# Routed experts' down projection: blocks of 128 and 48 gated columns, five matmuls for each tile

## The edit

The 176 gated columns are cut into a block of 128 and a rest of 48. The block takes three matmuls as before, now with 128 rows. The rest is written twice by VectorE, at columns 128 to 175 and 192 to 239 of a 256-column row, with 16 zero columns behind the first copy, so the turn puts it on rows 0 to 47 and 64 to 111. The rest's weights stand twice in the high buffer: the high part on rows 0 to 47, the low part on rows 64 to 111, zeros between. One matmul over 112 rows therefore gives high x high and high x low of the rest, and a second over 48 rows gives low x high. Down weights come in three DMAs a piece instead of four, and are converted in three activations and two subtractions for one each. GpSimd zeroes the gap rows once, and VectorE the gap columns. VectorE's product is now two instructions, of 128 columns and of 2 x 48.

```diff
     def downs(lo, hi):
         def parts(buf):
-            for e in range(lo, hi):
-                yield (buf[0:HALF, (e - lo) * 2 * D:(e - lo + 1) * 2 * D].rearrange("r (h d) -> r h d", h=2),
-                       we_down[e].rearrange("(h r) d -> r h d", r=HALF))
+            both = buf[:, 0:(hi - lo) * 2 * D].rearrange("r (e h d) -> r e h d", h=2, d=D)
+            for at, h, row0, row1 in ((0, 0, 0, P), (0, 1, P, DE), (P // 2, 1, P, DE)):
+                yield both[at:at + row1 - row0, :, h, :], we_down[lo:hi, row0:row1, :].rearrange("e r d -> r e d")
         return parts
 
     return [(0, 0, shared, 4), (1, 0, routed(we_gate, 0), 1), (1, E * DE, routed(we_gate, 1), 1), (2, 0, routed(we_up, 0), 1),
-            (1, 0, routed(we_up, 1), 1), (2, 0, downs(0, E // 2), E // 2), (0, 0, downs(E // 2, E), E // 2)]
+            (1, 0, routed(we_up, 1), 1), (2, 0, downs(0, E // 2), 3), (0, 0, downs(E // 2, E), 3)]
...
-        r_silu_out = [raw[0][:, i * DE:(i + 1) * DE] for i in range(2)]
-        r_hid_out = [raw[0][:, (2 + i) * DE:(3 + i) * DE] for i in range(2)]
-        yo = [raw[0][:, 4 * DE + i * D:4 * DE + (i + 1) * D] for i in range(YBUF)]
+        r_hid_out = [raw[0][:, i * 2 * P:(i + 1) * 2 * P] for i in range(2)]
+        r_hid_rest = [x[:, P:2 * P].rearrange("p (a n) -> p a n", a=2) for x in r_hid_out]
+        yo = [raw[0][:, 4 * P + i * D:4 * P + (i + 1) * D] for i in range(YBUF)]
+        r_silu_out = [raw[0][:, 4 * P + YBUF * D + i * DE:4 * P + YBUF * D + (i + 1) * DE] for i in range(2)]
...
-                yield (buf[0:HALF, 0:half * 2 * D].rearrange("r (e n) -> r e n", e=half),
-                       [wr_parts[0:HALF, e0:e0 + half, x, 2 * GU:2 * GU + 2 * D] for x in range(2)])
+                both = buf[:, 0:half * 2 * D].rearrange("r (e h d) -> r e h d", h=2, d=D)
+                rest = wr_parts[:, e0:e0 + half, 0, 2 * GU + D:2 * GU + 2 * D]
+                yield both[:, :, 0, :], [wr_parts[:, e0:e0 + half, x, 2 * GU:2 * GU + D] for x in range(2)]
+                yield both[0:REST, :, 1, :], (rest[0:REST], None)
+                yield both[AGAIN:AGAIN + REST, :, 1, :], (rest[AGAIN:AGAIN + REST],) * 2
...
             act.wait_ge(w_in[i], 16 * PIECES[i][3])
+            if i > 4:
+                act.wait_ge(gap_set, 1)
             for src, (high, _) in split_views(i):
                 act.activation(high, src, ACT.Copy).then_inc(w_high, 1)
...
-                        made = pe.transpose(hTP[i % 2][:, c, :], r_hid_out[i % 2][:, c * HALF:(c + 1) * HALF], ident[:])
+                        made = pe.transpose(hTP[i % 2][:, c, :], r_hid_out[i % 2][:, c * P:(c + 1) * P], ident[:])
...
-                    for c in range(2):
-                        w = [wr[0:HALF, bass.ds(off + (x * PER // 2 + 2 * GU + c * D), D)] for x in range(2)]
-                        made = three(ryP[i % 2], [r_hT(i, x)[:, c, :] for x in range(2)], w, c == 0, c == 1)
+                    high, low = (r_hT(i, x) for x in range(2))
+                    w_high, w_rest = (wr[:, bass.ds(off + (2 * GU + k * D), D)] for k in range(2))
+                    w_low = wr[:, bass.ds(off + (PER // 2 + 2 * GU), D)]
+                    pe.matmul(ryP[i % 2], low[:, 0, :], w_high, start=True, stop=False)
+                    pe.matmul(ryP[i % 2], high[:, 0, :], w_high, start=False, stop=False)
+                    pe.matmul(ryP[i % 2], high[:, 0, :], w_low, start=False, stop=False)
+                    pe.matmul(ryP[i % 2], high[0:AGAIN + REST, 1, :], w_rest[0:AGAIN + REST], start=False, stop=False)
+                    made = pe.matmul(ryP[i % 2], low[0:REST, 1, :], w_rest[0:REST], start=False, stop=True)
                     made.then_inc(rd_full, 1)
...
+                for x in r_hid_rest:
+                    dve.memset(x[:, :, REST:AGAIN], 0.0)
...
                         dve.wait_ge(r_silu, i + 1)
-                        dve.tensor_tensor(r_hid_out[i % 2], guP[i % 2][:, DE:2 * DE], r_silu_out[i % 2], ALU.mult).then_inc(r_hid, 1)
+                        dve.tensor_tensor(r_hid_out[i % 2][:, 0:P], guP[i % 2][:, DE:DE + P], r_silu_out[i % 2][:, 0:P], ALU.mult)
+                        dve.tensor_tensor(r_hid_rest[i % 2][:, :, 0:REST], guP[i % 2][:, DE + P:2 * DE].unsqueeze(1).to_broadcast([P, 2, REST]),
+                                          r_silu_out[i % 2][:, P:DE].unsqueeze(1).to_broadcast([P, 2, REST]), ALU.mult).then_inc(r_hid, 1)
...
+                rt.wait(pool, "a_rstd", LAST, 1)
+                pool.memset(wr_parts[P // 4:P // 2, :, 0, 2 * GU + D:2 * GU + 2 * D].bitcast(F32), 0.0).then_inc(gap_set, 1)
+                pool.wait_ge(gap_set, 1)
```

More of the change, by code:

```diff
@@ L1227, in ffn_pieces @@
     DS = ws_gate.shape[1]
-    HALF = DE // 2
     def shared(buf):
@@ L1266, in feed_forward @@
     DC = D // P
-    HALF = DE // 2
+    REST, AGAIN = DE - P, P // 2
     GU = 2 * DE
@@ L1282, in feed_forward @@
     ROUND = float(2 ** 23)
-    assert D == 2 * P and E == 8 and SC == 3 and HALF <= P and TILES == 2 * LAST + 2
+    assert D == 2 * P and E == 8 and SC == 3 and 0 < REST <= AGAIN and TILES == 2 * LAST + 2
     y_rows = nc.dram_tensor("y_rows", [2 * TOKENS + 2 * E * P, D], F32)
@@ L1337, in feed_forward @@
         xtP = [aux0[:, 0:DC * P].rearrange("p (c n) -> p c n", c=DC), rankB[:, 0:DC * P].rearrange("p (c n) -> p c n", c=DC)]
-        hTP = [aux1[0:HALF, 0:2 * P].rearrange("p (c n) -> p c n", c=2), logitB[0:HALF, 0:2 * P].rearrange("p (c n) -> p c n", c=2)]
+        hTP = [aux1[:, 0:2 * P].rearrange("p (c n) -> p c n", c=2), logitB[:, 0:2 * P].rearrange("p (c n) -> p c n", c=2)]
         ryP = [yP[:, 2 * i, :] for i in range(2)]
@@ L1348, in r_hT @@
         def r_hT(i, x):
-            return hid2[i % 2][x][0:HALF, 0:2 * P].rearrange("p (c n) -> p c n", c=2)
+            return hid2[i % 2][x][:, 0:2 * P].rearrange("p (c n) -> p c n", c=2)
         def tokens(t):
             return stream[:, t * TT:(t + 1) * TT, 0:D]
+        gap_set = sem("gap_set")
         names = ("band_set", "consts_set", "w_high", "w_low", "gate_full", "up_full", "silu_done",
@@ L1389, in split_views @@
                 e0 = (i - 5) * half
-                yield (buf[0:HALF, 0:half * 2 * D].rearrange("r (e n) -> r e n", e=half),
-                       [wr_parts[0:HALF, e0:e0 + half, x, 2 * GU:2 * GU + 2 * D] for x in range(2)])
+                both = buf[:, 0:half * 2 * D].rearrange("r (e h d) -> r e h d", h=2, d=D)
[3 more added lines that the diff above has]
+                yield both[AGAIN:AGAIN + REST, :, 1, :], (rest[AGAIN:AGAIN + REST],) * 2
         SPLITS = [len(list(split_views(i))) for i in CONVERTED]
+        LOWS = [sum(low is not None for _, (_, low) in split_views(i)) for i in CONVERTED]
         def splits_before(i):
@@ L1398, in lows_after @@
         def lows_after(i):
-            return shared_low if i == 0 else w_low, sum(SPLITS[(i > 0):CONVERTED.index(i) + 1])
+            return shared_low if i == 0 else w_low, sum(LOWS[(i > 0):CONVERTED.index(i) + 1])
         def act_high(act, i):
             act.wait_ge(w_in[i], 16 * PIECES[i][3])
+            if i > 4:
+                act.wait_ge(gap_set, 1)
             for src, (high, _) in split_views(i):
@@ L1408, in weight_low @@
             for k, (src, (high, low)) in enumerate(split_views(i)):
+                if low is None:
+                    continue
                 engine.wait_ge(w_high, splits_before(i) + k + 1)
```

## The program it belongs to

```
E, TOP_K, D, DE = 8, 2, 256, 176
h = silu(x @ We_gate[e]) * (x @ We_up[e])          # 176 gated columns for each expert e
routed = sum over the token's two experts e of combine[e] * (h @ We_down[e])
out = layernorm(x + shared + routed)
```

## Baseline

| what | us |
|---|---|
| median of 3 runs | 2203.15 |
| the profiled execution's own time | 2199.28 |
| its span | 2197.5 |
| TensorE busy over the span | 2138.6 (97%) |
| first matmul of the tile stage on the expert weights starts at | 1956.9 |
| last expert weight load of the tile stage starts at | 2113.9 |
| VectorE's last split of expert weights starts at | 1945.87 |
| each of two ScalarE splits of down weights (88 rows x 2048 columns) | 1.90 and 1.91 |
| first rows of the sorted tokens reach TensorE's turn at | 1954.95 |

### Profiler output for the unedited kernel

One profiled execution on the slowest core, in us unless ns is written; L12 is line 12 of the kernel. 1 busy time (PEld: TensorE's weight loads), 2 busy tenths in 40 slices (PEclk: granted clock), 3 DMA queues, 4 the chain that ended last, 5 costly groups with the idle time before them and its releaser, 6 DMA issues. The chain is left out here.

```text
span 2197.5 us, 46933 instructions
## 1 busy us (share of the span) xinstructions
PE 2138.6 (97%) x13589; PEld 1920.2 (87%) x13589; DVE 1606.4 (73%) x4579; ACT 1271.5 (58%) x2775; POOL 832.2 (38%) x1028
## 2 busy tenths in 40 slices
PE   8999999999999999999999999999999999889986
PEld 6899999988888899898898888888889998779985
DVE  5777777778777777777777777777787777665545
ACT  4555555655655556556555555656555565546644
POOL 5333333343333533343234533433335433054443
PEclk9999999999999999999999999999999999999998
DMA  3100100100000120100000201000001100234467
GB/s 114 49 19 19 38 20 15 39 20 21 20 20 16 35 65 20 34 20 16 19 21 20 74 20 39 21 21 20 16 20 45 35 5 1 79 105 123 122 126 158
DMA packets 99632, 93.02 MB, mean 42 GB/s; under 512 B 7657, under 2 KB 94969, under 8 KB 99289
## 3 DMA queue, kind: packets, MB, share of 16 engines
q1 hardware_dynamic: 84488, 64.28, 10.0%
q0 software_dynamic: 14928, 26.16, 4.7%
HBM read 66.34 MB, written 25.12 MB: 42 GB/s over the span
## 5 line engine op out<-in xcount | busy, mean ns | idle before, releaser
L1132 POOL TENSOR_SCALAR probs<-probs,inverse 128x128 f32<-128x128 f32 (+7 forms) x512 | 381.3, 747 | 768.5 <-DVE inverse L1050 767.9
L959 ACT ACTIVATE probs<-banks,shift 128x128 f32<-128x128 f32 (+7 forms) x512 | 379.3, 741 | 248.4 <-DVE shift L1044 244.5
L965 ACT ACTIVATE probsT_high<-turnP 128x512 fp32r<-128x512 f32 (+2 forms) x640 | 323.0, 532 | 182.9 <-PE turnP L886 178.2
L1054 DVE TENSOR_TENSOR probsT_low<-turnP,probsT_high 128x512 fp32r<-128x512 f32 (+2 forms) x640 | 375.0, 603 | 22.9 <-ACT probsT_high L965 20.2
L886 PE MATMUL turnP<-ident,probs 128*128 128x128 f32 x2304 | 339.5, 272 | 0.2 <-issue 0.2
L1041 DVE TENSOR_REDUCE row_max<-banks 128x1 f32<-128x128 f32 (+6 forms) x448 | 307.2, 686 | 0.2
L886 PEld LDWEIGHTS turnP<-ident,probs 128*128 128x128 f32 x2304 | 275.8, 140 | 30.5 <-issue 0.4
L803 PE MATMUL unitP<-probsT_high,v_low 128*128 128x512 f32 (+2 forms) x640 | 253.6, 396 | 4.0 <-DVE probsT_low L1054 3.2
L876 PE MATMUL banks<-kT_high,qT_high 128*128 128x512 f32 (+2 forms) x768 | 235.6, 361 | 7.6 <-issue 3.3
L803 PE MATMUL unitP<-probsT_high,v_high 128*128 128x512 f32 (+2 forms) x640 | 230.2, 360 | 0.0
L803 PE MATMUL unitP<-probsT_low,v_high 128*128 128x512 f32 (+2 forms) x640 | 230.1, 360 | 0.0
(11 more groups left out here) (275 smaller groups left out, 5174.9 us busy)
## 6 DMA issues: line engine op xcount, KB each, us to landing
x_stage<-x_disp SPq DMA_DIRECT2D x71, 129.0 KB
raw_wqk<-in_L_attn_w_q SPq DMA_DIRECT2D x64, 128.0 KB, 2.2
raw_wqk<-in_L_attn_w_k SPq DMA_DIRECT2D x64, 128.0 KB, 2.3
raw_wv<-in_L_attn_w_v SPq DMA_DIRECT2D x32, 256.0 KB, 2.7
raw_wo<-in_L_attn_w_o SPq DMA_DIRECT2D x32, 256.0 KB, 2.7
stream<-y_rows POOLq DMA_DIRECT2D x16, 512.0 KB, 6.9
x_stage<-in_L_attn_query SPq DMA_DIRECT2D x8, 512.0 KB, 4.5
stream<-in_L_attn_query SPq DMA_DIRECT2D x4, 1024.0 KB, 6.0
```

The costliest lines, as they stand in the source:

```text
L959: act.activation(probs[quad][:, i, 0:keys], slot[:, at0:at0 + keys], ACT.Exp, bias=shift[:, row:row + 1], scale=SCALE, accum_out=row_sum[: ...
L965: act.activation(high, source, ACT.Copy).then_inc(turn_high, 1)
L1054: dve.tensor_tensor(low, source, high.bitcast(F32), ALU.subtract).then_inc(turn_low_done, 1)
L1132: pool.tensor_scalar(r, r, inverse[:, row:row + 1], 1.0, ALU.mult, ALU.mult).then_inc(divided, 1)
```

## Forecast, written ahead of the run

TensorE was taken to bound the tile stage, busy 50.00 of 50 us. From 2203.15 us, 71 x 0.12 = 8.5 us saved and at most half a microsecond charged before the first tile gave 2195.0 us, between 2192.0 and 2199.0.

## Timing with the edit

The edit hardly moved the run time (+0.39%).

The changed kernel takes 2210.92 us (median of 7 runs, 2209.56 to 2212.93), the kernel before 2203.11 us (7 runs, 2200.56 to 2205.41). The ratio is 1.0039, with a 95% interval of 1.003 to 1.0049: slower by 7.8 us, where 8 us less were forecast. The profiled execution of the changed kernel took 2212.52 us, its span is 2210.7 us.

The account below looks back on a forecast made before the run.

Parts of the forecast that it names:

- The step that failed: Down projection: matmuls over 128 or 112 rows instead of 88 take no longer, as the columns streamed stay 256.
- The price of the removed matmul: Down projection in the tile stage: one matmul less a round saves 0.12 us, 8.5 us over 71 tiles.
- The rival: Tile stage: longer VectorE work enters the round, which gains 0.12 and loses 0.21 us; 2209.5 us; chance of slower 0.04.
- the estimate: VectorE's product in the tile stage: two instructions of 128 and 96 columns take 0.55 us, 0.21 more.
- the longer product stays hidden: VectorE in the tile stage: of 1.14 us before the low part's matmul, 0.8 us are left, so no cost.
- ScalarE's splits of the down weights: Ahead of the first tile: two splits grow by about 1.2 us each, charged at most half a microsecond.
- The tail: Behind the tiles: it moves forward whole, with no lengthening charged.
- the sum forecast: Whole kernel: 8.5 us saved in the tiles, at most half a microsecond charged ahead of them; 2195.0 us.

## Looking back

### Why the prediction was wrong

**The main cause.** The change takes one of six matmuls out of the down projection, but cuts the last of the five that remain to 48 contracted rows. Before and behind that one matmul TensorE no longer loads weights ahead: between the 112-row matmul and the turn that follows the 48-row one the trace shows 0.52 us where two steps take 0.24. A round pays 0.28 us for the short matmul and gains 0.12 us from the one removed; 71 x 0.16 = 11.4 us. Two runs show it from both sides. With the short matmul widened to 112 rows, and nothing else changed, the changed kernel takes 2193.3 us in place of 2210.9. With a single down matmul of the kernel before cut from 88 to 48 rows, that kernel takes 2223.3 us in place of 2204.1, a loss of 19.2 us where 71 x 0.28 is 19.9.

**The step that failed.** The prediction priced every matmul of 256 columns at 0.12 us, and so the removed one at 71 x 0.12 = 8.5 us. It argued that "Taking 128 or 112 rows instead of 88 should not lengthen them, since the columns streamed stay 256". For 128, 112 and also 72 rows this held in every trace. But the change has a matmul over 48 rows as well, which the argument passed over: it put that matmul's extra cost at nothing, though no row that it read showed a matmul over so few rows. Measured, it cost 0.28 us above the 0.12. The price of the removed matmul itself was right: with the fifth over 112 rows the mean round is 2.05 us against 2.16 before, 0.11 less.

**What the trace says of the mechanism.** In these traces a weight load of the down projection mostly starts under the matmul before it, about 0.11 us ahead of its own. In the changed kernel the 48-row load starts at 2053.17, 0.32 us after the load before it, and the turn's load 0.31 us after that. The turn writes another output tile than the down projection, and with the short matmul widened to 112 rows the same turn follows without a wait, so the second wait isn't one for the sum. Two matmuls over 48 rows side by side cost one such detour, to 48 rows and back, together (2.31 us a round, against 2.32 with one, in a single run); between those two the load comes ahead again, by 0.12 us. With the short matmul widened to 72 rows there is no detour. Going from 112 to 72 rows is a step of 40, and so is going from 88 to 48, which cost 0.28 us: the short count matters, not the size of the step. Why it does stays open.

The Trainium skill, "TensorEngine Tiling (Array Packing)", section "Key Properties", says that changing the tiling mode, and not just the tile, drains TensorE; its section "Available Configurations" lists arrays of 128, 64 and 32 rows. If a 48-row matmul ran as a 64-row tile, that would fit what was measured here, 0.28 us for going there and back; but the page gives no price, no record of these traces names the mode, and so this is not shown. The Trainium skill, "TensorE: Matmul & The Clock Gate", section "Why this matters for your kernels", says that a single matmul over 32 rows takes the time of one over 128. No run here times a matmul alone. Where two matmuls over 48 rows stand side by side, the second is recorded with 0.28 us, as one over 128 rows is; but a single one between longer ones cost 0.28 us more than they do.

**The rival was the wrong one.** The strongest way to slower was said to be VectorE's longer product, at 2209.5 us. The time came out close to that, by another mechanism. The two instructions of the product are 291 and 247 ns long, close to the estimate (0.55 us together), but they overlap: from the start of the product to the start of the low part it is 2053.31 - 2052.94 = 0.37 us in the changed kernel, and before it was 0.32 and 0.29 us in two rounds (2050.28 to 2050.60, 2052.53 to 2052.82). In the changed kernel the low part ends at 2053.72 and is needed at 2054.86, so the longer product stays hidden, as was forecast. The kernel with the fifth matmul over 112 rows has the same VectorE work and a round of 2.05 us.

**What held.** ScalarE's splits of the down weights grew as forecast (three of about 1.05 us, 3.08 together, for one of 1.90), and no cost of it shows on the path: the first gate matmul of the tile stage comes 73.7 us after VectorE's last step of the attention part's statistics (`a_spread`), 73.8 before. The tail did not lengthen: 82.4 us, 83.4 before.

**What is left of the sum.** 71 x 0.16 = 11.4 us would be lost in the tile stage, and in the profiled executions it grew by 8.9; with a tail 1.0 us shorter that is the 7.8 us of the medians. Some 2.0 us of the difference lie in the first rounds: from the first gate matmul to the third tile's it took 1961.76 - 1956.94 = 4.82 us before and 1964.95 - 1962.17 = 2.78 us after, where the kernel before began this stage at half the clock (below). The same 2 us help the kernel with 112 rows: 8.5 + 2.0 = 10.5 us, and its stage is 9.7 us shorter, its median 10.8 us. The prediction did not count the clock; without those 2.0 us this kernel's 2193.3 us would by estimate be 2195.3, which is what the sum forecast for the change without a dear matmul. Whether every execution of the kernel before starts the stage at the lower clock is not shown; the profiled one did.

### What to carry to other kernels

Price a matmul by its contracted rows as well as by its columns: in this stream, 72 to 128 rows cost 0.12 us each, while a 48-row matmul between longer ones cost 0.28 us more, over twice what removing a matmul brings. Where a remainder is short, widen it over rows that are already there (a second copy, zeros, a harmless extra product), or put the short ones side by side so that they share one detour (seen in one run). And where TensorE reads as 100% busy, count its matmuls in a fixed stretch before trusting the share: 370 against 323 in 50 us told what the busy time hid.

### What the runs showed of the hardware that was not expected

The detour to 48 rows and back costs 0.28 us at the full granted clock, in the changed kernel and in the kernel before with one matmul cut to 48 rows, and did not grow with a second short matmul beside the first. Where between 48 and 72 rows it sets in was not tried.

The kernel before starts its tile stage at the lower level of the clock, 1.2 GHz, and the changed one at 2.4 GHz. TensorE by windows (start:end, length, busy (instructions), granted clock, DMA share, GB/s), before:

```profile
1946.00:1950.00 4.00, 3.90 (x23) 1.00 0.18 66
1950.00:1954.00 4.00, 3.18 (x25) 1.00 0.14 43
1954.00:1956.00 2.00, 0.89 (x7) 0.85 0.41 115
1956.00:1958.00 2.00, 1.72 (x6) 0.50 0.47 129
1958.00:1960.00 2.00, 2.00 (x9) 0.50 0.51 132
1960.00:1962.00 2.00, 2.00 (x10) 0.50 0.51 121
```

After:

```profile
1955.00:1959.00 4.00, 3.21 (x20) 1.00 0.46 126
1959.00:1961.00 2.00, 1.83 (x16) 1.00 0.41 118
1961.00:1963.00 2.00, 0.83 (x5) 1.00 0.42 105
1963.00:1965.00 2.00, 2.00 (x16) 1.00 0.17 54
```

In the kernel before TensorE had been busy in 3.18 of 4 us from 1950 and in 0.89 of 2 us from 1954, waiting there for the DMA of the sorted rows, and then had 0.50 for some 6 us. In the changed kernel it had been busy in 3.21 of 4 us from 1955 and in 1.83 of 2 us from 1959, and then idled as well (0.83 of 2 us from 1961, with one wait of 1.34 us for VectorE), but the clock stayed at 1.00. The kernel before with the 48-row matmul had the slow start too (its first matmuls of the stage take up to 0.66 us), the changed kernel with its fifth matmul over 112 or over 72 rows had not.

Counted from `a_spread`, GpSimd's 16 sends of rows began at the same time in both kernels (39.3 us before, 39.4 after), but ended 3.7 us earlier in the changed one (63.3 us, 67.1 before): they took 24.0 us there and 27.8 before. Why stays open.
